# Step tables made inside the first node phase, whose rounds go in pairs

## What was changed

The class `Steps` replaces `phase_steps`. It has the same instructions on VectorE, GpSimd and SyncE, but as parts (`load`, `number`, `compute`, `store`) that the node phase calls, with tiles and semaphores of its own for each of the two tables. `phase_nodes_in` issues the table loads, then the first two feature loads, then the weights; VectorE computes both tables, then waits for the weights and starts. The rounds run in seven pairs. All tiles are doubled, half `h` has four of the eight banks, and the seven blocks of a round are mapped as four and then three (`LOW`, `HIGH`). Copies out of PSUM take the four or three blocks in one instruction. The next load is issued once the normalization has read the features.

```diff
-def phase_steps(nc, tag, tiles, cols, spare, dst_first, dst_last, step_tile, step_block, step_base):
+class Steps:
+    def __init__(self, nc, a, tag, tiles, cols, spare, first, last, to):
...
+    def load(self, sp):
+    def store(self, sp):
+    def number(self):
+    def compute(self, dve):
...
-def phase_nodes_in(nc, x, w, src_table, dst_table):
+def phase_nodes_in(nc, x, w, src_table, dst_table, plans):
+    TURNS = NODE_ITERS // 2
+    LOW, HIGH = slice(0, 4), slice(4, NB)
...
+        xb, cs, sq, xn, src, dst = (two(n, [P, NB, FEAT]) for n in ("xb", "cs", "sq", "xn", "src", "dst"))
+        mu, stat, log = two("mu", [P, NB]), two("stat", [P, 2, NB]), two("log", [P, 2, NB])
+        sT, vT = two("sT", [S, NB * P]), two("vT", [VD, NB * P])
...
             def _(sp):
+                for plan in plans:
+                    plan.load(sp)
+                for h in range(2):
+                    sp.dma_start(xb[h][:, :, :], xr[h]).then_inc(sem[h]["x_ready"], 16)
...
-                sp.wait_ge(weights, n)
-                with sp.Fori(0, NODE_ITERS) as i:
-                    sp.dma_start(xb[:, :, :], xr[i]).then_inc(x_ready, 16)
-                    hold(sp, sp_passed, (dst_kept, i + 1))
-                    sp.dma_start(dr[i], out2[:, :, :]).then_inc(stored, 16)
-                    hold(sp, sp_passed, (src_kept, i + 1))
-                    sp.dma_start(tr[i], out[:, :, :]).then_inc(stored, 16)
-                    hold(sp, sp_passed, (stored, 32 * i + 32))
+                for plan in plans:
+                    plan.store(sp)
...
+                def load(i, h):
+                    hold(sp, sp_passed, (sem[h]["normed"], i + 1))
+                    sp.dma_start(xb[h][:, :, :], xr[2 * i + 2 + h]).then_inc(sem[h]["x_ready"], 16)
+
+                def store(i, h):
+                    hold(sp, sp_passed, (sem[h]["dst_kept"], i + 2))
+                    sp.dma_start(dr[2 * i + h], dst[h][:, :, :]).then_inc(sem[h]["dst_stored"], 16)
+                    hold(sp, sp_passed, (sem[h]["src_kept"], i + 2))
+                    sp.dma_start(tr[2 * i + h], src[h][:, :, :]).then_inc(sem[h]["src_stored"], 16)
+
+                with sp.Fori(0, TURNS - 1) as i:
+                    for h in range(2):
+                        load(i, h)
+                    for h in range(2):
+                        store(i, h)
...
             def _(dve):
+                def keep(i, h, r, mapped, kept):
+                    n = r.stop - r.start
+                    wait(dve, h, mapped, i)
+                    p = banks[:, 4 * h:4 * h + n, :]
+                    v.tensor_tensor(dst[h][:, r, 0:S], p[:, :, S:2 * S], bc(bias[:, :], 1, n), ALU.add)
+                    v.tensor_copy(dst[h][:, r, S:FEAT], p[:, :, 2 * S + VD:2 * FEAT]).then_inc(sem[h][kept], 1)
+
+                def body(i, more):
+                    for h in range(2):
+                        norm(i, h)
+                    for h in range(2):
+                        dve.wait_ge(sem[h]["dst_stored"], 16 * (i + 1))
+                        keep(i, h, LOW, "mapped_low", "dst_low")
+                    if more:
+                        for h in range(2):
+                            sums(i + 1, h)
+                    for h in range(2):
+                        keep(i, h, HIGH, "mapped_high", "dst_kept")
+
+                for plan in plans:
+                    plan.compute(dve)
+                dve.wait_ge(weights, 16 * (8 + 2 * D))
...
             def _(act):
+                def body(i, more):
+                    for h in range(2):
+                        turned_out(i, h)
+                    for h in range(2):
+                        keep(i, h, LOW, low_ready, "src_low")
+                    if more:
+                        for h in range(2):
+                            root(i + 1, h)
+                    for h in range(2):
+                        keep(i, h, HIGH, high_ready, "src_kept")
...
             def _(pe):
+                def turn(i, h):
+                    hold(pe, pe_passed, (sem[h]["dst_kept"], i + 1))
+                    hold(pe, pe_passed, (sem[h]["src_kept"], i + 1))
+                    wait(pe, h, "normed", i)
...
+                with pe.Fori(0, TURNS) as i:
+                    for h in range(2):
+                        turn(i, h)
+                    for h in range(2):
+                        wait(pe, h, "turned_sb", i)
+                        maps(i, h, LOW, "mapped_low")
+                    for h in range(2):
+                        hold(pe, pe_passed, (sem[h]["dst_low"], i + 1))
+                        wait(pe, h, "src_low", i)
+                        maps(i, h, HIGH, "mapped_high")
...
-    phase_steps(nc, "quads", QUADS, QUAD_COLS, 0, t["quad_first"], t["quad_last"], quad_tile, quad_block, quad_base)
-    phase_steps(nc, "pairs", PAIRS, PAIR_COLS, RING, t["pair_first"], t["pair_last"], pair_tile, pair_block, pair_base)
-    phase_nodes_in(nc, t["x"], w, src_table, dst_table)
+    phase_nodes_in(nc, t["x"], w, src_table, dst_table,
...
```

More of the change, by code:

```diff
@@ new lines, with sb @@
+class Steps:
+    def __init__(self, nc, a, tag, tiles, cols, spare, first, last, to):
+        self.nc, self.tiles, self.cols, self.spare = nc, tiles, cols, spare
+        self.first, self.last, self.to = first, last, to
+        def sb(name, shape, dt=F32):
+            return a.sb(f"{tag}_{name}", shape, dt)
+        self.di, self.bi, self.bf = sb("di", [P, 2, tiles], I32), sb("bi", [P, 2, tiles], I32), sb("bf", [P, 2, tiles])
+        self.count, self.upto, self.start, self.shift, self.dshift, self.ones = (
+            sb(n, [P, tiles]) for n in ("count", "upto", "start", "shift", "dshift", "ones"))
+        self.junk = sb("junk", [P, 2, tiles])
+        self.si, self.sf, self.sf1, self.si4 = sb("si", [P, cols], I32), sb("sf", [P, cols]), sb("sf1", [P, cols]), sb("si4", [P, cols], I32)
+        self.acc, self.tf, self.ti = sb("acc", [P, 3, cols]), sb("tf", [P, 4, cols]), sb("ti", [P, 2, cols], I32)
+        self.loaded, self.numbered, self.counted, self.table_done, self.stored = (
+            a.sem(f"{tag}_{n}") for n in ("loaded", "numbered", "counted", "table_done", "stored"))
+    def load(self, sp):
+        sp.dma_start(self.di[:, 0, :], spread(self.first)).then_inc(self.loaded, 16)
+        sp.dma_start(self.di[:, 1, :], spread(self.last)).then_inc(self.loaded, 16)
+    def store(self, sp):
+        step_tile, step_block, step_base = self.to
+        sp.wait_ge(self.table_done, 1)
+        for n, where in enumerate((step_tile, step_block)):
+            sp.dma_start(where.rearrange("(c p) -> p c", p=P), self.ti[:, n, :],
+                         allow_slow_non_contiguous=True).then_inc(self.stored, 16)
+        sp.dma_start(step_base.rearrange("(c p) -> p c", p=P), self.tf[:, 2, :],
+                     allow_slow_non_contiguous=True).then_inc(self.stored, 16)
+    def number(self):
+        self.nc.gpsimd.iota(self.si[:, :], pattern=[[P, self.cols]], base=0, channel_multiplier=1).then_inc(self.numbered, 1)
+    def compute(self, dve):
+        v, tiles, cols, spare = self.nc.vector, self.tiles, self.cols, self.spare
+        di, bi, bf, count, upto, start, shift = self.di, self.bi, self.bf, self.count, self.upto, self.start, self.shift
+        dshift, ones, junk, si, sf, sf1, si4 = self.dshift, self.ones, self.junk, self.si, self.sf, self.sf1, self.si4
+        acc, tf, ti, loaded, numbered = self.acc, self.tf, self.ti, self.loaded, self.numbered
+        c = Chain(dve, self.counted)
+        v.memset(ones[:, :], 1.0)
+        dve.wait_ge(loaded, 32)
+        c.link(v.tensor_scalar(bi[:, :, :], di[:, :, :], 7, None, ALU.arith_shift_right))
+        c.link(v.tensor_copy(bf[:, :, :], bi[:, :, :]))
+        if spare:
+            v.memset(bf[:, 1, tiles - 1:tiles], float(BLOCKS - 1))
+            c.link(v.memset(bf[:, 0, 0:1], 0.0))
+            c.link(v.scalar_tensor_tensor(bf[:, 0, 1:], bf[:, 1, :tiles - 1], 1.0, bf[:, 0, 1:], ALU.add, ALU.min))
+        c.link(v.scalar_tensor_tensor(count[:, :], bf[:, 1, :], 1.0, bf[:, 0, :], ALU.add, ALU.subtract))
+        c.link(v.tensor_tensor_scan(upto[:, :], ones[:, :], count[:, :], 0.0, ALU.mult, ALU.add))
+        c.link(v.tensor_tensor(start[:, :], upto[:, :], count[:, :], ALU.subtract))
+        c.link(v.tensor_tensor(shift[:, :], bf[:, 0, :], start[:, :], ALU.subtract))
+        v.tensor_copy(dshift[:, 0:1], shift[:, 0:1])
+        c.link(v.tensor_tensor(dshift[:, 1:], shift[:, 1:], shift[:, :tiles - 1], ALU.subtract))
+        dve.wait_ge(numbered, 1)
+        c.link(v.tensor_copy(sf[:, :], si[:, :]))
+        if spare:
+            c.link(v.tensor_scalar(sf1[:, :], sf[:, :], 1.0, None, ALU.add))
+            c.link(v.tensor_scalar(si4[:, :], si[:, :], spare - 1, None, ALU.bitwise_and))
+        for col in range(cols):
+            for n, what in enumerate((ones, dshift)):
+                c.link(v.scalar_tensor_tensor(junk[:, n, :], start[:, :], sf[:, col:col + 1], what[:, :],
```

(185 more changed lines are left out.)

## The computation

```python
s, v = _eq_ln(node_input, ln1_w0, ln1_b0, ln1_w1)      # norm of scalars and of vectors
src_s = s @ msrc_ws
src_v = jnp.einsum('nud,uk->nkd', v, msrc_wv)
dst_s = s @ mdst_ws + mdst_bs
dst_v = jnp.einsum('nud,uk->nkd', v, mdst_wv)
ms = src_s[edge_src] + dst_s[edge_dst]                 # later, by edge
mv = src_v[edge_src] + dst_v[edge_dst]
...
```

## Baseline

| | before |
|---|---|
| median of 3 runs | 13555.83 us |
| profiled execution, its own time | 13673.01 us |
| span of its trace | 13671.2 us |
| mean granted TensorE clock | 0.823 |
| TensorE / VectorE / ScalarE / GpSimd busy | 67% / 60% / 44% / 46% of the span |
| first table load to first feature load | 0.73 to 114.88 us |
| first feature load to first load of the attention phase | 114.88 to 613.60 us |

### One profiled run, no edit

How to read it: one execution, slowest core, us unless ns; L and a number is a source line. 1 busy time by engine, 2 the same in 40 slices (tenths; PEclk the granted TensorE clock), 3 DMA queues, 4 the chain that set the end, 5 groups by cost and what they waited for, 6 DMA issues and landing times. The chain is left out here.

```text
span 13671.2 us, 200613 instructions
## 1 busy us (share of the span) xinstructions
PE 9179.0 (67%) x51550; PEld 7295.5 (53%) x51550; DVE 8141.7 (60%) x20601; ACT 6038.4 (44%) x14838; POOL 6330.4 (46%) x5659
## 2 busy tenths in 40 slices
PE   2366666666666666666626776667777777777766
PEld 1245455444445555454516775546666666666656
DVE  3255556555555555555567774556666666666654
ACT  0145555555555555455520001235555555555542
POOL 0055555555555555555518880014444444444430
PEclk7588888888888888888868886668888889888888
DMA  1122222222222222222225551124444444444443
GB/s 36 51 70 78 77 77 80 74 78 76 75 78 75 76 78 76 73 76 77 74 72 172 174 173 34 32 64 129 127 129 130 129 126 128 128 126 129 129 119 107
DMA packets 1025157, 1301.84 MB, mean 95 GB/s; under 512 B 356443, under 2 KB 662017, under 8 KB 1024517
## 3 DMA queue, kind: packets, MB, share of 16 engines
q1 hardware_dynamic: 773636, 838.93, 19.1%
q0 software_dynamic: 251136, 459.61, 13.3%
HBM read 830.83 MB, written 467.10 MB: 95 GB/s over the span
## 5 line engine op out<-in xcount | busy, mean ns | idle before, releaser
L1593 POOL DMA_INDIRECT conv_src<-conv_table,conv_pair x1872 | 1964.0, 1049 | 2170.0 <-DVE conv_prod L1756 1632.5
L573 POOL DMA_INDIRECT att_srcg<-src_table,att_rec x1680 | 1719.8, 1024 | 2292.5 <-DMA att_rec<-in_att_rec 1155.1
L1684 ACT ACTIVATE conv_scaled<-conv_onehot,conv_pair 128x128 f32<-128x128 f32 x5592 | 1659.1, 387 | 1617.5 <-DVE conv_onehot L1722 663.2
L632 PE MATMUL att_banks<-att_ident,att_ch 128*128 128x128 f32 (+1 forms) x5004 | 788.9, 294 | 1861.2 <-ACT att_chT L721 1524.0
L573 POOL DMA_INDIRECT att_dstg<-dst_table,att_rec x1680 | 1741.4, 1037 | 564.9 <-issue 560.0
L632 PEld LDWEIGHTS att_banks<-att_ident,att_ch 128*128 128x128 f32 (+1 forms) x5004 | 586.5, 144 | 2100.4 <-ACT att_chT L721 1618.6
L1766 DVE SCALAR_TENSOR_TENSOR conv_acc<-conv_acc,conv_keep,conv_banks 128x320 f32<-128x320 f32 x1856 | 904.3, 508 | 835.9 <-PE conv_banks L1648 661.9
L1626 PE MATMUL conv_banks<-conv_w_last,conv_hid 64*128 64x224 f32 x1858 | 684.5, 453 | 925.6 <-DVE conv_prod L1756 911.3
L839 DVE TENSOR_TENSOR att_ch<-att_wS,att_m 128x512 f32<-128x512 f32 x418 | 289.2, 692 | 1613.1 <-ACT att_wS L713 1249.1
L1639 PE MATMUL conv_banks<-conv_prod,conv_onehot 128*128 128x192 f32 x3712 | 1136.0, 392 | 0.0
L645 PE MATMUL att_banks<-att_w_b,att_chT 128*128 128x224 f32 x3328 | 1059.0, 402 | 1.9 <-issue 1.8
(11 more groups left out here) (339 smaller groups left out, 23018.0 us busy)
## 6 DMA issues: line engine op xcount, KB each, us to landing
agg<-conv_acc SPq DMA_DIRECT2D x928, 288.0 KB
attend_msg<-messages SPq DMA_DIRECT2D x520, 320.0 KB, 3.0
messages<-att_msg SPq DMA_DIRECT2D x416, 320.0 KB
conv_pair<-in_conv_rec SPq DMA_DIRECT2D x944, 70.0 KB
att_es<-in_att_es SPq DMA_DIRECT2D x212, 256.0 KB
conv_src<-conv_table,conv_pair POOLq DMA_INDIRECT x1872
out_row<-agg SPq DMA_DIRECT2D x14, 2016.0 KB, 10.0
att_srcg<-src_table,att_rec POOLq DMA_INDIRECT x1680
```

The source lines that it names most:

```text
L573: g.indirect_dma_start(out=rows[slot][:, u, :], out_offset=None, in_=table[:, :], in_offset=bass.IndirectOffsetOnAxis(ap=rec[q][:, UNIT * ...
L632: last = t.transpose(banks[0:hi - lo, BT + c % 2, u * P:u * P + P], ch[h][:, u, lo:hi], ident[:, :])
L1593: g.indirect_dma_start(out=src[q][:, u, 0, :], out_offset=None, in_=x_table[:, :], in_offset=bass.IndirectOffsetOnAxis(ap=ends[q][:, u // ...
L1684: last = s.activation(scaled[h][:, u, d, :], onehot[h][:, u, :], ACT.Copy, scale=geo[q][:, u // 2, u % 2, PLANE_AT[d]:PLANE_AT[d] + 1])
```

## Forecast, written ahead of the run

Paired node rounds were bound by the larger of TensorE's and VectorE's sums. Start 58.4 us, pairs 210, plus 12 and 6, ends near 287 instead of 613.6: 13555.8 - 326 = 13230, predicted 13232 us, range 13180 to 13290.

## On the chip

The edit saved 3.3% of the run time.

| | before | after |
|---|---|---|
| median of the timed executions | 13577.84 us (10 runs) | 13125.41 us (9 runs) |
| ratio of the times, 95% interval | | 0.9669 (0.9643 to 0.9695) |
| profiled execution, its own time / span | 13673.01 / 13671.2 us | 13127.06 / 13125.3 us |
| mean granted TensorE clock | 0.823 | 0.835 |
| first load of the attention phase | 613.60 us | 260.96 us |

The kernel is 3.3% faster, 452 us between the medians. The stretch that was rewritten gives 352.6 us of it (613.60 - 260.96). Some 100 us come from phases that the change does not touch.

What follows compares the result with a forecast made beforehand.

Steps and rivals of the forecast that it cites:

- The sign: Whole kernel: claimed faster by over 0.5% with chance 0.96, within 0.03, slower 0.01.
- The start of the rounds: Node phase: both tables made back to back on VectorE, 5.4 + 52 + about 1 = 58.4 us, before the rounds start.
- The cycle of a pair: Node phase: two rounds together cost the larger of TensorE's and VectorE's sums, taken as 30 us, seven pairs 210 us.
- 32 by TensorE's work: Pair of node rounds: 29 us of TensorE work at the earlier clock plus about 3 us of waiting.
- 28 by VectorE's: Pair of node rounds: 16 us of VectorE work, partly following the first maps, estimated at a 28 us cycle.
- the 22 us named for full clock: Pair of node rounds: TensorE's sum would be near 22 us at full clock instead of 32.
- The 18 us set aside: Node phase, beside the pairs: 12 us of first sums, roots and normalization, 6 us of last copies and stores.
- The step that failed: Everything behind the first 613.6 us: nothing there is edited, so the sum gave it no change.
- The strongest way to the other side: Later phases: 2.5% lost over 13050 us by lower clock or other table placement, giving 13560 us; slower had chance 0.01.

## Looking back

### Why the prediction was wrong

The prediction was a gain of 326 us, to 13232 us (13180 to 13290). Measured were 13125 us, a ratio of 0.9669, that is 449 us (414 to 485). The sign and the cause of the larger part were right; the time lay 55 us below the range.

**The main cause of the gain.** Before, the rounds of seven blocks had one buffer each and no engine overlapped another: 35.6 us a round, of which TensorE worked 14.4. In pairs two rounds take 27.3 us on average; in one pair of 27.75 us TensorE was busy for 24.58. With the paired rounds alone attention started 298 us earlier, and the kernel took 0.9725 of the time before. The tables bring the rest of the first stretch, 55 us, since VectorE makes both in one go while weights and features land: the first round's sums start at 60.84 us, when before the first feature load was only issued at 114.88. Moving the tables alone, with the feature load behind their stores, gave 33 us.

**The start of the rounds,** with both tables made back to back, was forecast near 58.4 us; it was 60.84. Right within 2.4 us.

**The cycle of a pair** was forecast at 30 us, between 32 by TensorE's work and 28 by VectorE's, and measured at 27.3. No row gives that 28, nor the 22 us named for full clock. The term that was mis-sized is TensorE's work, taken as 2 x 14.4 us at the clock of before. Over the phase it fell from 202 to 160 us, to 23 us a pair, at a granted clock of 0.67 of 2.4 GHz instead of 0.54. VectorE did not set the cycle: in the pair shown it was busy for 14.3 us and waited 13 for TensorE's maps. The shorter cycle is 19 us over seven pairs. The 18 us set aside for the first sums and the last copies and stores were too many by 9: 260.96 - 60.84 - 7 x 27.3 leaves 9. The phase ended at 261 us instead of the 287 forecast, 26 us of the miss.

**The step that failed** is that the sum put everything behind the rewritten stretch at no change, for the one reason that nothing there is edited. The convolution phase, whose text is the same, became 85 us shorter (4100.1 and 4104.5 us in two profiles of before, 4015.4 after). Without these 85 us the time would have been near 13210 us, inside the range (an estimate: 13125 + 85); the missed 26 us of the first stretch alone would not have left it. Instructions of the convolution are fetched again in each of its 29 turns: some twelve packets of 8 KB a turn, where the attention phase had 4 packets in 6100 us. Before, VectorE stood still for 2 us between two products in 28 turns, 55 us, waiting for no semaphore. The new program has 30 more instructions on VectorE ahead of that loop, and this stall is gone from its trace. That the stall is a wait for instructions is inferred, from those packets and its place right behind the loop's start; that it goes and comes with the loop's place is measured. Moving VectorE's loop by 30 increments of an unused semaphore, in the kernel before and with nothing else changed, shortened the convolution from 4100 to 4035 us and the kernel by 0.6% (0.3 to 0.9); moving all engines' loops gave 4022 us and 0.6% as well. Pushing VectorE's loop 226 instructions on in the changed kernel made its convolution 4109 us, as long as before, and the kernel took 0.9741 of the time before instead of 0.9669; a third of that difference is the increments themselves. Of the gain, some 350 us are thus the change's own design; some 85 us are luck of where the loops landed, of which moving VectorE's alone gave 65. The remaining 10 us or so are not traced: the phases between attention and convolution took 2178 us before and 2154 after, but 2154 and 2182 in the two kernels of before with loops moved.

**The strongest way to the other side** was that later phases lose 2.5% by a falling clock or by another placement of the tables. Up to 7000 us the granted clock behind the rewritten stretch was 0.83 before and after; what moved was the placement of instructions, and it made the kernel faster. In the attention phase, which is not fetched again in each turn, no gain or loss is seen: 6337 and 6249 us in two profiles of before, 6252 after.

**What stays open.** With 456 us of pause put behind the node phase, the changed kernel took 542 us more, so 86 us were lost behind the pause. Its convolution took 4063 us, 48 more than without, with no stall between its products. VectorE's loop lay one instruction from where it lay with the paired rounds alone, which gave 4029 us, so its place does not explain this. The other engines' loops lay 4 to 13 instructions apart between those two. So what a later start or the clock costs the later phases is not bounded by these runs to better than that, and the 65 and 85 us are single readings of a stretch that lay between 4015 and 4063 us in five kernels without the stall. The 0.6% of the whole time, taken over several executions each in both shifted kernels, does not hang on them.

### What to carry to other kernels

Rounds that use four engines one after the other with one buffer are worth a second set of tiles before anything else: here the same work went from 35.6 to 13.7 us a round. Ask for the first data ahead of small, slow stores on the same queue; behind them the features took 20 us. And where a stretch fetches instructions in every turn, as the convolution with its 513 instructions a turn on VectorE did here, a change anywhere ahead of it may move its time: here by 2% of the stretch, 0.6% of the kernel. Look for idle time that ends on "issue" once a turn inside a run of instructions that has no waits, count the instruction packets in that stretch, and compare a change to a build in which only the loop's place is shifted before crediting it.

### What the runs showed of the hardware

- The convolution, with a loop of 513 instructions on VectorE, took some 12 instruction packets of 8 KB per turn over all engines, 339 in 4000 us with the stall and 332 in 3800 us without it; the attention phase, with 264 instructions on VectorE, had 4 in 6100 us.
- The stall that went and came with the loop's place was 2 us between two products, in 28 turns, and without it the stretch was 65 us shorter; with the loop pushed on in the changed kernel, VectorE waited 4.5 us ahead of the first product of a turn instead of 1.6, and the stretch was 94 us longer.
- The first features, loaded behind the stores of a table of 1024 rows, were used 20 us after the load was issued (62.55 and 82.59 us), where the same load alone took about 4 us (issued at 114.88, used at 119.03).
- Two profiled executions of one program differed by 88 us in the attention phase (6337 and 6249 us) and by 4 us in the convolution.
- With 226 semaphore increments in a row ahead of it VectorE's first instruction of the convolution came after 41.1 us of idle time instead of 9.9, an estimate of some 0.14 us for each.
